# Raw weights in three buffers, and the second expert product in eight pieces woven into the next expert's first product

## What was changed

The raw weights of an expert's two matrices go in turn through three half buffers instead of two, the third laid over the part of the hidden activations (`h1`) that the narrow group 0 leaves free. Their first loads come with image 1 instead of at the start, and the next load after each low half goes three halves ahead. The two maxima of an expert may be taken before the scaling of the expert before is done (`am` and `wscale` are doubled), the steps of experts 0 and 1 hang on later attention steps, behind the score masks, and the high half of the second matrix is written by ScalarE instead of GpSimd. W1 and W2 of the attention get a semaphore of their own, which is awaited after the folding of the query and key weights. The second product of an expert comes in eight pieces of six matmuls, each between two first-product blocks of the next expert, and the turning back of an expert's result moves one expert later; the last expert's second product of a group goes into the next part. In the attention the rounds of the choice are placed otherwise, and the second norm stands ahead of the last of them. The load of an image's text rows is issued right after the store of the image two before.

```diff
--- before.py
+++ after.py
@@ -97,7 +97,7 @@
 GAP_ROUTE = 6
 GAP_ROUND = 4
 GAP_REST = 8
-COST = {"gather": 0.648, "mm1": 6 * 0.324, "mm2": 12 * 0.324, "back": 1.3}
+COST = {"gather": 0.648, "mm1": 6 * 0.324, "mm2": 6 * 0.324, "back": 1.3}
 def chunks(g):
@@ -143,25 +143,25 @@
         front += [(GAP[p], ("attn", i, p)) for p in (5, 6, 7)]
         if chosen is not None:
             front += [(0, ("turnp", chosen)), (0, ("choose", chosen, -1))]
-        front += [(GAP[8], ("attn", i, 8))] + choose(1)
+        front += choose(3) + [(GAP[8], ("attn", i, 8))] + choose(1)
         if more:
-            front += [(0, ("attn", i + 1, 0))] + choose(1)
-        front += [(GAP[9], ("attn", i, 9))] + choose(2)
+            front += [(0, ("attn", i + 1, 0))]
+        front += [(GAP[9], ("attn", i, 9))] + choose(1)
         if more:
             front += [(0, ("norm1", i + 1))]
-        front += [(GAP[10], ("attn", i, 10))] + choose(2)
+        front += [(GAP[10], ("attn", i, 10))]
         if more:
             front += [(GAP[1], ("attn", i + 1, 1))] + choose(1)
             front += [(GAP[2], ("attn", i + 1, 2))] + choose(1)
-        front += [(0, ("post", i))] + choose(2)
+        front += [(0, ("post", i))] + choose(1)
         if more:
             front += [(GAP[3], ("attn", i + 1, 3))]
+        front += [(0, ("norm2", i))] + choose(1)
+        if more:
+            front += [(GAP[4], ("attn", i + 1, 4))]
         front += choose(ROUNDS)
         if chosen is not None:
             front += [(0, ("topk", chosen))]
-        front += [(0, ("norm2", i))]
-        if more:
-            front += [(GAP[4], ("attn", i + 1, 4))]
         front += [(GAP[11], ("attn", i, 11))]
         if chosen is not None:
             front += [(0, ("index", chosen))]
@@ -177,38 +177,45 @@
 def expert_steps():
-    def begin(e):
-        return [("mm1", e, 0), ("mm1", e, 1)] + ([("gather", e + 1, hf) for hf in range(DH)] if (e + 1) % NE else [])
-    parts, steps = [], [("gather", 0, hf) for hf in range(DH)] + begin(0)
-    for e in range(NX):
-        steps += [("mm1", e, 2), ("mm1", e, 3)] + ([("back", e - 1)] if e else [])
-        steps += [("mm1", e, f) for f in range(4, FO)]
-        halves = [[("mm2", e, dh, half) for dh in range(DH)] for half in range(2)]
-        if (e + 1) % NE:
-            steps += begin(e + 1) + halves[0] + halves[1]
-        elif e + 1 < NX:
-            parts.append(steps)
-            steps = [("gather", e + 1, hf) for hf in range(DH)] + halves[0] + begin(e + 1) + halves[1]
-        else:
-            steps += halves[0] + halves[1] + [("back", e)]
-    return parts + [steps]
+    def phase(e):
+        first, second = [("mm1", e, f) for f in range(FO)], [("mm2", e - 1, f) for f in range(FO)]
+        back = [("back", e - 2)] if e >= 2 else []
+        turn = [("gather", e + 1, hf) for hf in range(DH)] if (e + 1) % NE else []
+        if e == 0:
+            return [("gather", 0, hf) for hf in range(DH)] + first[0:2] + turn + first[2:]
+        if e % NE == 0:
+            woven = back + [("gather", e, hf) for hf in range(DH)] + second[0:2]
+            woven += [first[0], second[2], first[1], second[3], turn[0], second[4], turn[1]]
+            return woven + [first[2], second[5], first[3], second[6], first[4], second[7]] + first[5:]
+        woven = [first[0]] + back + [first[1]] + turn[0:1] + [second[0]] + turn[1:2] + [second[1]]
+        for f in range(2, FO - 1):
+            woven += [first[f], second[f]]
+        return woven + [second[FO - 1], first[FO - 1]]
+    parts = [[step for e in range(NE * g, NE * (g + 1)) for step in phase(e)] for g in range(NG)]
+    parts[-1] += [("back", NX - 2)] + [("mm2", NX - 1, f) for f in range(FO)] + [("back", NX - 1)]
+    return parts
 def prepare_steps():
     at = {}
-    for n in range(2):
-        for key, step in ((("attn", n, 5), ("reduce", n, 0)), (("attn", n, 7), ("reduce", n, 1)),
-                          (("attn", n, 9), ("scales", n)), (("attn", n, 9), ("hi", n, 0)), (("attn", n, 9), ("hi", n, 1)),
-                          (("post", n), ("lo", n, 0)), (("attn", n, 11), ("lo", n, 1))):
-            at.setdefault(key, []).append(step)
+    for key, step in ((("attn", 0, 6), ("reduce", 0, 0)), (("attn", 0, 6), ("reduce", 0, 1)),
+                      (("attn", 0, 6), ("reduce", 1, 0)), (("attn", 0, 9), ("scales", 0)),
+                      (("attn", 0, 9), ("hi", 0, 0)), (("attn", 0, 9), ("hi", 0, 1)), (("attn", 1, 1), ("lo", 0, 0)),
+                      (("attn", 1, 6), ("lo", 0, 1)), (("attn", 1, 6), ("reduce", 1, 1)), (("attn", 1, 9), ("scales", 1)),
+                      (("attn", 1, 9), ("hi", 1, 0)), (("attn", 1, 9), ("hi", 1, 1)), (("attn", 2, 1), ("lo", 1, 0)),
+                      (("attn", 2, 6), ("lo", 1, 1))):
+        at.setdefault(key, []).append(step)
     for n in range(2, NE):
-        for key, step in ((("mm2", n - 2, 0, 0), ("reduce", n, 0)), (("mm2", n - 2, 1, 0), ("reduce", n, 1)),
-                          (("mm1", n - 1, 2), ("scales", n)), (("mm1", n - 1, 3), ("hi", n, 0)),
-                          (("mm1", n - 1, 3), ("hi", n, 1)), (("mm1", n - 1, 5), ("lo", n, 0)),
-                          (("mm1", n - 1, 7), ("lo", n, 1))):
+        for key, step in ((("mm1", n - 1, 0), ("reduce", n, 0)), (("mm1", n - 1, 1), ("reduce", n, 1)),
+                          (("mm1", n - 1, 3), ("scales", n)), (("mm1", n - 1, 3), ("hi", n, 0)),
+                          (("mm1", n - 1, 5), ("lo", n, 0)), (("mm1", n, 0), ("hi", n, 1)),
+                          (("mm1", n, 2), ("lo", n, 1))):
             at.setdefault(key, []).append(step)
     return at
@@ -352,9 +359,26 @@
         yT = sb("yT", [P, DH, SL])
         h1f = sb("h1f", [P, 2, 2, SL])
         h1 = sb("h1", [P, 2, 2, FO, SL], F16)
-        raw = sb("raw", [P, 2, WH])
+        raw2 = sb("raw2", [P, 2, WH])
+        holes = h1[:, :, :, :, :].rearrange("p e k f n -> p e (k f n)").bitcast(F32)
+        raw = [raw2[:, k, :].rearrange("p (a b) -> p a b", a=2) for k in range(2)]
+        raw.append(holes[:, :, FO * SL // 2:FO * SL // 2 + WH // 2])
+        def half_of(n, k):
+            return raw[(2 * n + k) % 3]
+        def hidden(e):
+            n = SIZES[group_of(e)] * CAP
+            return h1[:, e % 2, :, :, :].rearrange("p k f n -> p (k f n)")[:, 0:2 * FO * n]\
+                .rearrange("p (k f n) -> p k f n", k=2, f=FO)
+        def split_half(n, k, part):
+            return wr[:, n % 2, k, part, :].rearrange("p (a b) -> p a b", a=2)
         aw32 = h1f[:, :, :, :].rearrange("p a b n -> p (a b n)")[:, 0:NR * D]\
             .rearrange("p (k h n) -> p k h n", k=NR, h=DH)
...
@@ -443,13 +468,19 @@
                         q = EX + PATCH * half
                         sp.dma_start(xt[q:q + PATCH, :, :], rows(half, 0)).then_inc(d_x, 16)
                         sp.dma_start(xe[q:q + PATCH, :, 0:WPIX - JH * half], rows(2, JH * half)).then_inc(d_x, 16)
-                    if i >= 2:
-                        sp.wait_ge(c_h2, i - 1)
+                def load_text(i):
                     sp.dma_start(h[:, i % 2, 2, :], txt[i]).then_inc(d_h[i % 2], 16)
                 def load_raw(n, k):
-                    src = (w1[n].rearrange("(h p) f -> p h f", h=DH), w2[n].rearrange("(o p) d -> p o d", o=FO))[k]
-                    sp.dma_start(raw[:, k, :].rearrange("p (a b) -> p a b", a=src.shape[1]), src).then_inc(d_raw[k], 16)
+                    dst = half_of(n, k)
+                    for a in range(2):
+                        if k == 0:
+                            sp.dma_start(dst[:, a, :], w1[n, P * a:P * (a + 1), :]).then_inc(d_raw[(2 * n + k) % 3], 16)
+                        else:
+                            sp.dma_start(dst[:, a, :].rearrange("p (o d) -> p o d", d=D),
+                                         w2[n, FF // 2 * a:FF // 2 * (a + 1), :].rearrange("(o p) d -> p o d", p=P))\
+                                .then_inc(d_raw[(2 * n + k) % 3], 16)
                 def place(g):
@@ -473,17 +504,21 @@
                 sp.dma_start(cst[:, C_KD:C_ALL], const[:, C_KD:C_ALL]).then_inc(d_cst, 16)
                 load_image(0)
+                load_text(0)
                 sp.dma_start(posb[0:HP, :, :], pos[0].rearrange("(c p) d -> p c d", c=2)).then_inc(d_pos, 16)
                 sp.dma_start(bebc, be.partition_broadcast(P)).then_inc(d_pos, 16)
                 sp.dma_start(cst[:, C_DQ:C_KD], const[:, C_DQ:C_KD]).then_inc(d_decay, 16)
-                load_raw(0, 0)
-                load_raw(0, 1)
                 for step in steps:
                     if step[0] == "attn" and step[2] == 0 and step[1] + 1 < B:
                         i = step[1]
                         sp.wait_ge(M_EMB, i + 1)
                         load_image(i + 1)
+                        if i == 0:
+                            load_text(1)
+                            load_raw(0, 0)
+                            load_raw(0, 1)
+                            load_raw(1, 0)
```

(94 more changed lines are left out.)

## The program it belongs to

```python
# x: (32, 3, 224, 224), txt: (32, 128, 256); 196 patches + 128 text rows = 324 rows of 256 per image
h = tok_ref(x, W_embed, b_embed, pos_embed)          # patches @ W_embed + bias + position
h = jnp.concatenate([h, txt], axis=1)
h = h + attn_ref(layernorm(h), Wq, Wk, Wv, W1, W2, gn_w, gn_b)   # retention, 8 heads of 32, gated
h = h + ffn_ref(layernorm(h), gate_w, w1, w2)

def ffn_ref(x, gate_w, w1, w2):       # 8 experts, w1 (8, 256, 1024), w2 (8, 1024, 256)
    k = int(2.0 * t / e)              # 81 rows per expert and image
    probs = softmax(jnp.einsum('ntd,ed->nte', x, gate_w), axis=-1)
    g, m = jax.lax.top_k(probs.transpose(0, 2, 1), k)
    xin = x[batch_idx, m]
    h = jax.nn.gelu(jnp.einsum('nekd,edf->nekf', xin, w1), approximate=False)
    h = jnp.einsum('nekf,efd->nekd', h, w2)
    return jnp.zeros((n, t, d)).at[batch_idx, m].add(g[..., None] * h)
```

## Baseline

| what | value |
|---|---|
| time, median of 3 runs | 2096.03 us (2094.15 to 2098.59) |
| profiled execution | 2102.84 us, its span 2101.0 us |
| TensorE busy (PE) | 1734.9 us, 83% |
| VectorE busy (DVE) | 1310.2 us, 62% |
| ScalarE (ACT), GpSimd (POOL) busy | 794.5 us, 797.4 us, 38% each |
| DMA | 304.60 MB, mean 145 GB/s |
| granted TensorE clock, whole span | 0.909 |
| TensorE busy from 220 to 520 us | 197.3 of 300 us |
| TensorE busy from 520 to 1720 us | 1094.2 of 1200 us |
| VectorE busy from 220 to 520 us | 212.4 of 300 us |

### Profiler output for the unedited kernel

One profiled execution on the slowest core, in us unless ns is written; L12 is line 12 of the kernel. 1 busy time (PEld: TensorE's weight loads), 2 busy tenths in 40 slices (PEclk: granted clock), 3 DMA queues, 4 the chain that ended last, 5 costly groups with the idle time before them and its releaser, 6 DMA issues. The chain is left out here.

```text
span 2101.0 us, 37989 instructions
## 1 busy us (share of the span) xinstructions
PE 1734.9 (83%) x15037; PEld 1348.1 (64%) x15037; DVE 1310.2 (62%) x3275; ACT 794.5 (38%) x1494; POOL 797.4 (38%) x606
## 2 busy tenths in 40 slices
PE   2566676557999899989998999989998999789897
PEld 1444665456777567757776777767775777566576
DVE  3677676677656665676667565766567656844422
ACT  0110232233444344424444344434443444335455
POOL 0120243225442444325432544244433543264454
PEclk9666876778999899989999999989998999989999
DMA  9665565766787677768777678757876877345575
GB/s 158 87 141 99 70 131 168 151 128 159 162 159 153 139 161 157 151 112 168 159 157 145 121 152 161 149 136 155 160 150 131 168 159 153 84 135 154 152 202 163
DMA packets 215210, 304.60 MB, mean 145 GB/s; under 512 B 60386, under 2 KB 189626, under 8 KB 196602
## 3 DMA queue, kind: packets, MB, share of 16 engines
q1 hardware_dynamic: 138930, 123.86, 37.0%
q10 hardware_dynamic: 20552, 135.65, 18.9%
q0 software_dynamic: 55552, 42.68, 12.8%
HBM read 242.52 MB, written 59.41 MB: 144 GB/s over the span
## 5 line engine op out<-in xcount | busy, mean ns | idle before, releaser
L732 PE MATMUL pf<-xin,wr 128*128 128x324 f16 (+1 forms) x3456 | 491.0, 291 | 67.1 <-ACT h1f L870 42.5
L1348 POOL DMA_INDIRECT out_dram<-y,slout x200 | 363.1, 1815 | 420.8 <-ACT y L898 369.0
L754 PE MATMUL pf<-h,wr 128*128 128x324 f16 (+1 forms) x3456 | 485.6, 296 | 0.5 <-issue 0.5
L732 PEld LDWEIGHTS pf<-xin,wr 128*128 128x128 f16 x3456 | 316.0, 99 | 199.7 <-ACT h1f L870 63.4
L1203 DVE SCALAR_TENSOR_TENSOR h<-h1f,wsc,h 128x648 f16<-128x648 f32 (+1 forms) x288 | 242.2, 843 | 299.4 <-ACT h L878 296.7
L754 PEld LDWEIGHTS pf<-h,wr 128*128 128x128 f16 x3456 | 325.5, 101 | 117.3 <-issue 1.3
L1333 POOL DMA_INDIRECT xg<-x_split,idx x256 | 261.6, 1022 | 258.6 <-PE pf L712 144.3
L870 ACT ACTIVATE h1f<-pf,wsc 128x324 f32<-128x324 f32 (+1 forms) x576 | 276.7, 497 | 205.3 <-PE pf L732 198.2
L887 ACT COPY yT<-pf 128x324 f32<-128x324 f32 (+1 forms) x144 | 57.3, 399 | 549.6 <-PE pf L754 549.6
L533 PE MATMUL pa<-we,xt 128*98 128x256 f32 x768 | 175.0, 385 | 0.0
L878 ACT ACTIVATE h<-h1f,wsc 128x648 f16<-128x648 f32 (+1 forms) x216 | 167.5, 775 | 7.0
(11 more groups left out here) (144 smaller groups left out, 2332.9 us busy)
## 6 DMA issues: line engine op xcount, KB each, us to landing
wr<-w_split ACTq DMA_DIRECT2D x128, 1024.0 KB, 6.8
xt<-in_x_dram SPq DMA_DIRECT2D x160, 196.0 KB, 6.5
xt<-in_x_dram SPq DMA_DIRECT2D x96, 189.0 KB, 12.0
raw<-in_L_ffn_w_dram SPq DMA_DIRECT2D x16, 1024.0 KB, 10.0
w_split<-wr SPq DMA_DIRECT2D x16, 1024.0 KB, 5.1
xe<-in_x_dram SPq DMA_DIRECT2D x32, 196.0 KB, 9.6
out_dram<-h SPq DMA_DIRECT2D x32, 196.0 KB
x_split<-xhl SPq DMA_DIRECT2D x32, 196.0 KB
```

Of the source, the lines that this page charges most:

```text
L732: last = pe.matmul(pf[:, m % 2, 0:n], wr[:, e % 2, 0, wp, o:o + P], xin[:, e % 2, hf, xp, 0:n], start=k == 0, stop=k == 5)
L754: last = pe.matmul(pf[:, 2 + dh, 0:n], wr[:, e % 2, 1, wp, o:o + P], h1[:, e % 2, hp, f, 0:n], start=k == 0, stop=k == 3 * FO - 1)
L1348: pool.indirect_dma_start(out=out_rows, out_offset=bass.IndirectOffsetOnAxis(ap=slout[0:n, g % 2, e % NE, c:c + 1], axis=0), in_=y[0:n, e ...
```

## Measured

Change in run time: +0.54%.

The changed kernel takes 2108.72 us (median of 9 runs, 2103.66 to 2112.48), against 2096.03 us before (9 runs). The ratio is 1.0054 with a 95% interval of 1.0037 to 1.0071: slower by half a per cent, where 2045 us had been forecast. The profiled execution has a span of 2104.4 us, against 2101.0 us before.

What follows compares the result with a forecast made beforehand. TensorE was taken as the bound, except where group 0's weights are split and engines wait in order. Credits 25 + 10 + 18 = 53 us off 2096 gave about 2043; predicted 2045 us, 2008 to 2085 with 8 chances in 10.

Steps and rivals of the forecast that it cites:

- The third raw buffer, credited with 25 us in group 0: While the first expert group's weights are split, loads start one half earlier; 25 of VectorE's 39.9 us wait credited.
- off the path: Scaling of the second matrix moves from GpSimd to ScalarE, claimed off the path; no time credited or charged.
- The rival that was named in the forecast: Preparation running into image 2: maxima and ScalarE's scaling hold up attention and gelus, about 2115 us; slower given 0.09.
- The start, credited with 10 us: At the start, 2 MB fewer raw loads and earlier folding save 10 of TensorE's 29.3 us wait for attention weights.
- The weave, credited with 18 us for the gelu waits: Second-product pieces between first-product blocks fill the 42.5 us gelu wait; some reappears at attention steps, so 18 us credited.
- gaps the plan only shifts: At attention steps, gaps are only shifted and some of the filled gelu wait reappears; no separate size given.

## Afterwards

### Why the prediction was wrong

**The main cause of the measured outcome.** Weaving the second product took away the work that had stood between two users of the same PSUM banks, so TensorE now waits for VectorE to free them: 100.0 us over the whole run, against 3.6 us before. The expert's rows are gathered by transposes into the same two PSUM banks that the first product's blocks use, and its third block may not start before VectorE has copied the gathered rows of the next expert out. In the kernel before, the 48 matmuls of a whole second product stood between that gather and the third block, 24 at a group's first expert; the weave left 12, and 6 at a group's first expert. VectorE works in order and comes to the copy late. This is TensorE in the changed kernel around one such place (columns: start, duration, engine, line, operation, tiles, count, and the idle time ahead with its releaser):

```profile
1110.23 0.99 PE L769 MATMUL pf<-xin,wr 128*128 128x324 f16 x6
1111.06 0.46 PE L749 MATMUL pf<-ident,xg 81*128 81x81 f16 x8
1111.35 0.99 PE L788 MATMUL pf<-h,wr 128*128 128x324 f16 x6
1112.18 0.46 PE L749 MATMUL pf<-ident,xg 81*128 81x81 f16 x8
1112.48 0.99 PE L788 MATMUL pf<-h,wr 128*128 128x324 f16 x6
```

```profile
1116.97 1.80 PE L769 MATMUL pf<-xin,wr 128*128 128x324 f16 x6 [3.50 <-DVE xin L1224]
```

and VectorE in the same stretch, busy without a gap, with a choice round and the next image's statistics ahead of the copy:

```profile
1112.12 0.48 DVE L1185 MAX8 top<-val 32x8 f32<-32x331 f32 x1
...
1113.59 0.67 DVE L1064 TENSOR_TENSOR h<-pa,posb 98x512 f32<-98x512 f32 x1
1114.30 1.08 DVE L965 BATCH_NORM_STATS2 st<-h 128x6 f32<-128x256 f32 x3
1115.41 0.31 DVE L969 BATCH_NORM_AGGREGATE mv<-st 128x2 f32<-128x6 f32 x3
1115.64 0.86 DVE L1237 SCALAR_TENSOR_TENSOR h<-h1f,wsc,h 128x648 f16<-128x648 f32 x1
1116.42 0.90 DVE L1224 COPY xin<-pf 128x648 f16<-128x648 f16 x2
```

Ten of these waits from 520 to 1720 us are of 3.5 to 3.7 us: five inside a group, like this one, and five at a group's first expert. With only the second-product pieces shifted so that 18 matmuls stand there, the changed kernel took 2055.38 us instead of 2108.72, a ratio to the kernel before of 0.979 instead of 1.005; with 30 matmuls 2050.59 us. Taking the weave away altogether won less, 2088.22 us, since its gain went too.

**What the waits cost in all.** Over six steady expert groups (from the 2nd to the 8th copy of the token indices, which comes once per group) the kernel before took 1344.6 us, the changed kernel 1389.0, with 18 matmuls of distance 1340.4, with 30 matmuls 1337.5. In this order, each line gives the stretch, its length, then busy us and count of TensorE, weight loads, VectorE, ScalarE, GpSimd, then the granted clock, the DMA share and GB/s:

```profile
498.30:1842.90 1344.60, 1222.61 (x10666) 937.52 (x10664) 878.95 (x2270) 558.27 (x1023) 541.48 (x430) 0.96 0.73 148
466.10:1855.10 1389.00, 1225.82 (x10672) 954.64 (x10670) 896.34 (x2271) 568.34 (x1022) 565.07 (x430) 0.95 0.70 144
464.20:1804.60 1340.40, 1206.70 (x10673) 943.27 (x10672) 905.83 (x2271) 567.07 (x1024) 556.60 (x430) 0.96 0.73 149
468.70:1806.20 1337.50, 1224.84 (x10672) 952.14 (x10670) 909.63 (x2271) 564.77 (x1024) 548.83 (x430) 0.95 0.73 150
```

The change made TensorE idle 163.2 instead of 122.0 us there, and its busy time hardly moved (1225.8 against 1222.6 us): nearly the whole loss is waiting. The `xin` waits in the same stretches, of the changed kernel, with 18 and with 30 matmuls:

```profile
PE pf L769 <- DVE xin L1224: 50.9, 24, 4.5
...
PE pf L769 <- DVE xin L1224: 12.6, 6, 2.1
...
PE pf L768 <- DVE xin L1223: 2.7, 6, 0.5
```

With 30 matmuls these waits fell by 48.2 us and the stretch by 51.5 us, about their own length. With 18 matmuls they fell by 38.3 us and the stretch by 48.7 us; there TensorE's busy time fell too, by 19.1 us, at a granted clock of 0.96 against 0.95.

What the clock does behind one such wait is not fixed by the wait's length. Two waits of the changed kernel, of 3.50 and of 3.69 us, and two of the kernel with 18 matmuls, of 2.10 and of 2.11 us, with the stretch behind each:

```profile
1117.00:1123.00 6.00, 6.00 (x25) 3.88 (x26) 3.29 (x12) 0.53 (x1) 0.00 (x0) 0.50 1.17 123
...
1193.00:1199.00 6.00, 5.77 (x37) 4.50 (x38) 0.59 (x3) 1.24 (x2) 4.90 (x5) 1.00 1.16 120
```

```profile
1097.00:1103.00 6.00, 6.00 (x41) 4.63 (x40) 4.53 (x19) 2.20 (x4) 1.62 (x1) 1.00 1.17 123
...
872.50:874.50 2.00, 2.00 (x9) 1.16 (x8) 1.79 (x10) 0.00 (x0) 0.00 (x0) 0.50 1.16 107
```

A granted clock of 0.50 is 1.2 of 2.4 GHz, and 6 us at it cost some 3 us more. From 520 to 1720 us the clock fell to 0.50 behind seven of the ten waits of 3.5 to 3.7 us in the changed kernel, for 3 to 6 us, and stayed at 1.00 behind three; behind the five waits of 2.1 us with 18 matmuls it fell three times, for about 3 us, and stayed at 1.00 twice. The Trainium skill, page "TensorE: Matmul & The Clock Gate", section "What's actually happening", says that the array's clock is halved after recent idleness and that activity releases it; the trace agrees in kind, and the length of a wait alone does not tell here whether the clock falls.

**The third raw buffer, credited with 25 us in group 0.** This step failed too. It took VectorE's wait of 39.9 us for raw weights to be what holds TensorE. In the changed kernel that wait did fall, to 18.4 us from 220 to 520 us, but with the new preparation alone (no weave, old choice order) VectorE still waited 33.7 us for raw weights from 200 to 500 us, 18.3 and 15.4 us in the two kinds of buffer, and the first expert group, from the 1st to the 2nd copy of the token indices, grew from 281.7 to 285.2 us. It was the weave that shortened this group: with it and the same order of the choice it took 262.1 us. With the new preparation alone TensorE's wait for split weights fell from 15.8 to 6.5 us, but others took its place: TensorE waited for gelus behind ScalarE, which has both high halves to write at 2.0 us each and stands for their scales:

```profile
ACT wr L951 <- DVE wsc L1261: 25.9, 6, 7.4
DVE am L1240 <- DMA raw<-in_L_ffn_w_dram: 18.3, 5, 6.3
DVE am L1240 <- DMA h<-in_L_ffn_w_dram: 15.4, 2, 9.8
PE pf L764 <- DVE wr L1267: 6.5, 3, 2.3
```

TensorE's own waits for gelus there, from 190 to 520 us, in the same kernel:

```profile
PE pf L764 <- ACT h1f L898: 29.3, 5, 10.2
```

Before they were 8.7 us. That ScalarE's added work, "off the path" in the forecast, is the whole of this was not separated. The rival that was named in the forecast, maxima and ScalarE's scaling in the way of the first images and gelus, shows in this row, but it is not what made the kernel slower: the new preparation alone took 2091.67 us, no longer than the kernel before in the same set (2099.37 us). That its 2115 us lie near the measured 2108.72 us is luck.

**The start, credited with 10 us.** Right in kind: TensorE's wait for the attention weights fell from 29.3 to 23.3 us, and with the new preparation alone the first copy of the token indices came 14.1 us earlier. The new order of the choice brought it some 3 us further forward (from 202.6 to 199.3 us without a weave, from 203.6 to 200.6 us with it). How the 14.1 us divide between the later raw loads and the later wait for W1 and W2 was not tried.

**The weave, credited with 18 us for the gelu waits.** This is the step that turned the sign. Of the 42.5 us for gelus 3.7 us were left. The failed step was "second-product pieces between the first-product blocks fill that wait", with the rest reappearing at attention steps only. It put the new wait for the gathered rows at nothing, and it measured 100.0 us. It looked at what the pieces go between and not at what they had stood behind: the long second product was also VectorE's time to free the banks. Where that time is kept, the weave is worth more than I credited: with 30 matmuls of distance and the old choice order the kernel took 2041.70 us, against 2091.67 us without a weave. That this lies near the forecast 2045 us does not bear the sum out, since the kernel is another one and the gain came in other places.

**The order of the choice, not in the sum.** It was passed over as "gaps the plan only shifts". The second norm and the next image's state now stand ahead of the last rounds on VectorE, while TensorE reaches the turning of the indices soon after the norm's transposes, and waits 8.5 us a group for `pack`, the chosen rows that VectorE packs behind the last round (before, it waited there 1.0 us, for `x2T`, with 4.0 us for `s` and 2.5 us for `xs` ahead of it). Putting the old order back brought the six steady groups from 1389.0 to 1370.9 us, 18.1 us; without a weave it brought nothing (1349.0 against 1349.3 us), though TensorE waited 33.6 us for `pack` in the new order, and with 30 matmuls of distance 11.5 us. It is the smaller of the two causes.

### What to carry to other kernels

When work is woven between two users of the same bank or buffer, count what stood between the release and the next use before, and keep that distance: one engine's long stretch is another's time to drain. Look at what the granted clock does behind a wait on TensorE too, and look at all waits of a kind: behind seven of ten waits of 3.5 to 3.7 us it fell here and behind three it did not, and a single place would have shown a rule that is not there. A wait on a side engine, however long its row, is no credit at its length until the rows of the bounding engine show what it holds up there: VectorE's 39.9 us came with 15.8 us of TensorE's, and other waits took their place.

### What the runs showed of the hardware

A small VectorE addition on SBUF, 128x256 float32, takes 0.43 us in most images, but 2.98 us in the changed kernel beside a GpSimd subtraction that starts inside it; it ends 0.29 us behind that.

```profile
912.24 2.98 DVE L1091 TENSOR_TENSOR sbd<-sbd 128x256 f32<-128x256 f32 x1
912.60 2.33 POOL L1344 TENSOR_TENSOR xhl<-xs,xhl 128x768 f16<-128x768 f32 x1
```

It stands between the choice rounds in every steady group and falls inside the wait of 8.5 us for `pack`. The Trainium skill, page "SBUF — State Buffer", section "SBUF: two separate sides", says that VectorE and GpSimd share one port pair, which a VectorE operation with two SBUF inputs takes against a GpSimd operation that reads SBUF, that the first to start holds it to its end and the other blocks; the duration agrees with such a block, but the order of the records does not, for here the addition's begins 0.36 us before GpSimd's. In the kernel before the same addition took 1.43 us at this place, and with the new choice order and no weave at most 0.77 us anywhere. With the weave and the old choice order it took 2.97 us as well, where nothing waits for `pack`, even in the fastest kernel here (2041.70 us). What it alone costs was not tried.
